# Turning the next unit's normalised rows in the unit ahead of it, in a twelve-stage decoder kernel

## What was changed

The transposes and the copy to `xnT` of a unit move into the unit ahead of it, behind the last reading of `xnT` there, into a PSUM bank that is free at that place; two new semaphores (`turned`, `features`) carry them over the boundary. The unit's first projections wait for `features` only, not for the end of the unit ahead: `Entry` splits the wait into `early` (the weights) and `over` (the end of the unit ahead), and on TensorE `over` comes behind the first projections. ScalarE, VectorE and GpSimd still wait for the end of the unit ahead at their start. The units of the selective scan and of the last stage take no turned rows from ahead, as before, and the local attention's first layer now reads `xnT`. In most units VectorE and GpSimd make the normalised rows of the next unit later than before; banks are exchanged where that is needed. The diff, cut to the classes and to three kinds of units (the others follow the same pattern):

```diff
@@ -438,7 +438,7 @@
 
     def entry(self, ln, name, seg):
 
-        waits = [(ln.done, ln.finished)] if ln.finished else []
+        waits = []
...
         return waits
+
+
+class Entry:
+
+
+
+    def __init__(self, net, ln, seg, engines):
+        self.weights = {e: net.entry(ln, e, seg) for e in ENGINES}
+        self.done, self.finished, self.engines = ln.done, ln.finished, engines
+
+    def early(self, eng):
+        name = [e for e in ENGINES if eng in self.engines[e]][0]
+        for sem, n in self.weights[name]:
+            eng.wait_ge(sem, n)
+
+    def over(self, eng):
+        if self.finished:
+            eng.wait_ge(self.done, self.finished)
+
+    def __call__(self, eng):
+        self.over(eng)
+        self.early(eng)
...
-    def __init__(self, net, ln, k, row):
-        self.ln, self.k, self.x, self.xn, self.to_come = ln, k, net.x[:, row, :, :], ln.rows[k % 2], []
-        self.statistics, self.variance, self.deviation, self.normed = ln.normed
+
+    def __init__(self, net, ln, k, j, row):
+        self.ln, self.k, self.j, self.x, self.xn = ln, k, j, net.x[:, row, :, :], ln.rows[k % 2]
+        self.now, self.to_come = [], []
+        self.statistics, self.variance, self.deviation, self.normed, self.turned, self.features = ln.normed
...
-    def tensor(self, pe, s, bank):
-        for t in range(NT):
-            yield
-            self.wait(pe, t + 1)
-            last = pe.transpose(bank[:, tile(t)], self.xn[:, t, :], self.ln.net.w("ident"))
-        last.then_inc(*s.up("normT_in_psum"))
-
-    def vector(self, v):
+    def wait_features(self, eng):
+
+        eng.wait_ge(self.features, self.j + 1)
+
+    def wait_read(self, eng):
+
         for m in self.to_come:
+            if m.j is not None:
+                m.wait_features(eng)
+
+    def tensor(self, pe, bank, norms):
+        for m in norms:
+            if m.j is not None:
+                for t in range(NT):
+                    yield
+                    m.wait(pe, t + 1)
+                    last = pe.transpose(bank[:, tile(t)], m.xn[:, t, :], m.ln.net.w("ident"))
+                last.then_inc(m.turned, 1)
+
+    def scalar(self, act, bank, norms):
+        for m in norms:
+            if m.j is not None:
+                yield
+                act.wait_ge(m.turned, m.j + 1)
+                act.activation(m.ln.xnT[:, :], bank, ACT.Copy).then_inc(m.features, 1)
...
+    def means(self, v, norms):
+        for m in norms:
             ln = m.ln
...
             last.then_inc(m.variance, 1)
+
+    def apply(self, v, norms):
+        for m in norms:
+            ln = m.ln
...
+    def vector(self, v):
+        for norms in (self.now, self.to_come):
+            yield from self.means(v, norms)
+            yield from self.apply(v, norms)
+
     def gpsimd(self, g):
-        for m in self.to_come:
+        for m in [*self.now, *self.to_come]:
             ln = m.ln
             yield
             g.wait_ge(m.variance, m.k + 1)
...
@@ -761,15 +813,14 @@
     drop = sb("drop", [P, S2])
     value = vt[:, :] if wv else ctxtok
     scores = ps(1, 0, NT * S2).rearrange("p (t k) -> p t k", t=NT)
+    turn_bank = 0 if wo else 3
 
     def tensor(pe):
-        enter(pe)
+        enter.early(pe)
+        norm.wait_features(pe)
         pe.matmul(ps(1, 0, S2), w(wk), ctxT, start=True, stop=True).then_inc(*s.up("k_in_psum"))
         if wv:
             pe.matmul(ps(2)[0:S2, 0:D], ctxT, w(wv), start=True, stop=True).then_inc(*s.up("v_in_psum"))
-        yield from norm.tensor(pe, s, ps(0))
-        yield
-        pe.wait_ge(*s.at("normT_ready", 1))
         pe.matmul(ps(3), w(wq), ln.xnT[:, :], start=True, stop=True).then_inc(*s.up("q_in_psum"))
         yield
         pe.wait_ge(*s.at("q_ready", 1))
@@ -777,6 +828,9 @@
         for t in range(NT):
             last = pe.matmul(scores[:, t, :], qT[:, tile(t)], kT[:, :], start=True, stop=True)
...
         last.then_inc(*s.up("scores_in_psum"))
+        yield
+        enter.over(pe)
+        yield from norm.tensor(pe, ps(turn_bank), norm.to_come)
         yield
         if wv:
...
@@ -791,6 +845,7 @@
             pe.matmul(ps(3), value, aT[:, :], start=True, stop=True).then_inc(*s.up("o_in_psum"))
             yield
             pe.wait_ge(*s.at("oT_ready", 1))
+            norm.wait_read(pe)
             for t in range(NT):
...
@@ -807,7 +862,6 @@
             act.activation(kT[:, :], kT[:, :], ACT.Copy, scale=w(kd)).then_inc(*s.up("k_ready"))
         else:
             act.activation(kT[:, :], ps(1, 0, S2), ACT.Copy).then_inc(*s.up("k_ready"))
-        yield from norm_scalar(ln, s, act, ps(0))
         yield
...
@@ -820,6 +874,7 @@
         yield
         act.wait_ge(*s.at("aT_in_psum", 1))
         act.activation(aT[:, :], ps(2)[0:S2, :], ACT.Copy).then_inc(*s.up("aT_ready"))
+        yield from norm.scalar(act, ps(turn_bank), norm.to_come)
         yield
         if wo:
             act.wait_ge(*s.at("o_in_psum", 1))
...
@@ -832,7 +887,7 @@
     def vector(v):
         enter(v)
         st = ln.vec_steps
-        yield from norm.vector(v)
+        yield from norm.means(v, norm.to_come)
         yield
...
     def tensor(pe):
-        enter(pe)
-        yield from norm.tensor(pe, s, ps(0))
-        yield
-        pe.wait_ge(*s.at("normT_ready", 1))
+        enter.early(pe)
+        norm.wait_features(pe)
         for t in range(NT):
             last = pe.matmul(ps(3)[:, E * t:E * t + E], ln.xnT[:, tile(t)], w("m1_wg"), start=True, stop=True)
         last.then_inc(*s.up("logits_in_psum"))
+        yield
+        enter.over(pe)
 
...
                     last.then_inc(*s.up("expert_in_psum"))
+        yield from norm.tensor(pe, ps(0), norm.to_come)
+        yield
+        pe.wait_ge(*s.at("bias_added", 2))
...
     def scalar(act):
         enter(act)
-        yield from norm_scalar(ln, s, act, ps(0))
...
+        yield from norm.scalar(act, ps(0), norm.to_come)
...
     def gpsimd(g):
         enter(g)
@@ -1638,6 +1707,8 @@
                     yield from choice()
                 if e >= 1:
                     yield from add(i, e - 1)
+                if i == 0 and e == 3:
+                    yield from norm.vector(v)
...
     def tensor(pe):
-        enter(pe)
-        yield from norm.tensor(pe, s, ps(0))
-        yield
-        pe.wait_ge(*s.at("normT_ready", 1))
+        enter.early(pe)
+        norm.wait_features(pe)
         pe.matmul(ps(1), w("a2_wk"), ln.xnT[:, :], start=True, stop=True)
         pe.matmul(ps(2), w("a2_wks"), ln.xnT[:, :], start=True, stop=True).then_inc(*s.up("k_in_psum"))
         for t in range(NT):
             last = pe.matmul(ps(3)[:, tile(t)], ln.xnT[:, tile(t)], w("a2_wv"), start=True, stop=True)
         last.then_inc(*s.up("v_in_psum"))
+        yield
+        enter.over(pe)
         for j in range(J):
             last = pe.matmul(ps(0)[0:32, 3 * j:3 * j + 3], ln.xnT[:, 32 * j:32 * j + 32], w("a2_wg"), start=True, stop=True)
         last.then_inc(*s.up("gates32_in_psum"))
...
@@ -1812,6 +1883,7 @@
                 yield from scores(i)
             if i >= 6:
                 yield from values(i - 6)
+        yield from norm.tensor(pe, ps(1), norm.to_come)
         yield
         pe.wait_ge(*s.at("o_ready", NG))
         for t in range(NT):
...
                     yield from shift(g)
+            if i == J:
+                yield from norm.means(v, norm.to_come)
             if i % GR == 0 and GR <= i <= J:
                 yield from weigh(i // GR - 1)
+            if i == J:
+                yield from norm.apply(v, norm.to_come)
             if i >= 9 and i % GR == 1:
                 yield from pick(i // GR - 2)
         st.link(v.tensor_tensor(x, x, bc(w("a2_bo"), NT), ALU.add))
...
     def tensor(pe):
-        enter(pe)
-        yield from norm.tensor(pe, s, ps(0))
-        yield
-        pe.wait_ge(*s.at("normT_ready", 1))
...
+        enter.early(pe)
+        norm.wait_features(pe)
         for t in range(NT):
             last = pe.matmul(ps(1)[:, E * t:E * t + E], ln.xnT[:, tile(t)], w("m2_wg"), start=True, stop=True)
         last.then_inc(*s.up("logits_in_psum"))
         for c in range(C):
             yield
+            if c == 2:
+                enter.over(pe)
             if c == 3:
                 pe.wait_ge(*s.at("logits_ready", 1))
             pe.matmul(ps(hidden_bank[c]), w("m2_wd", c * P, (c + 1) * P), ln.xnT[:, :], start=True, stop=True)\
               .then_inc(*s.up("hidden_in_psum"))
         yield
+        pe.wait_ge(*s.at("hidden_ready", 3))
+        yield from norm.tensor(pe, ps(0), norm.to_come)
+        yield
         pe.wait_ge(*s.at("gate_ready", 1))
         pe.wait_ge(*s.at("hidden_ready", C))
         for t in range(NT):
@@ -2061,6 +2140,7 @@
         last.then_inc(*s.up("gateT_in_psum"))
         yield
         pe.wait_ge(*s.at("gateT_ready", 1))
+        norm.wait_read(pe)
         for c in range(C):
             pe.matmul(ps(spread_bank[c]), w("pairpick", c * P, (c + 1) * P), gateT[:, :], start=True, stop=True)\
```

(58 more changed lines are left out.)

76 lines of the change are left out of this document (42 added, 34 removed).

## What the kernel has to compute

```python
def _layernorm(x, axis=-1, eps=1e-05):
    m = jnp.mean(x, axis=axis, keepdims=True)
    v = jnp.var(x, axis=axis, keepdims=True)
    return (x - m) / jnp.sqrt(v + eps)
...
    x = x + _L0_attn_ref(_layernorm(x, axis=-1), L0_attn_Wq, ...)
    x = x + _L0_xattn_ref(_layernorm(x, axis=-1), ctx_1024, ctx_1024, ...)
    x = x + _L0_ffn_ref(_layernorm(x, axis=-1), L0_ffn_wqkv, ...)
    ...
    x = x + _L3_ffn_ref(_layernorm(x, axis=-1), L3_ffn_w_gate, L3_ffn_w_up, L3_ffn_w_down)
```

## Baseline

| quantity | before |
|---|---|
| time, median of 3 (lowest to highest) | 2509.95 us (2505.46 to 2511.8) |
| time of the profiled execution | 2501.56 us |
| its span | 2499.8 us |
| mean granted TensorE clock | 0.825 of full speed |
| TensorE matmul busy | 1946.5 us (78%) |
| VectorE busy | 1644.7 us (66%) |
| ScalarE busy | 1030.2 us (41%) |
| GpSimd busy | 584.6 us (23%) |

### Profiler output for the unedited kernel

The page is one execution under the profiler, slowest core; times in us unless marked ns, Lnnn a source line. Parts: engine busy times, 40 slices in busy tenths (PEclk is TensorE's granted clock), DMA queues, the critical chain, the costliest instruction groups (busy, mean ns, idle before and its releaser), DMA issues. The chain is left out here.

```text
span 2499.8 us, 31121 instructions
## 1 busy us (share of the span) xinstructions
PE 1946.5 (78%) x11378; PEld 1099.6 (44%) x11378; DVE 1644.7 (66%) x3698; ACT 1030.2 (41%) x1610; POOL 584.6 (23%) x520
## 2 busy tenths in 40 slices
PE   4787887878787877799899767778876766689973
PEld 2453634445363232367676545555532222233321
DVE  6666657575666454453536797895469998985566
ACT  1236464564644343343333223233245345334561
POOL 0003323241321010010001353531025534631000
PEclk8888999999898677899999778866567776798975
DMA  4002122130302000000000000000000000000000
GB/s 158 1 1 64 35 52 47 26 72 18 81 1 88 1 1 1 1 22 1 1 1 1 1 1 1 1 1 1 0 0 1 0 0 0 0 1 1 1 5 13
DMA packets 19223, 43.77 MB, mean 18 GB/s; under 512 B 5323, under 2 KB 7935, under 8 KB 18175
## 3 DMA queue, kind: packets, MB, share of 16 engines
q1 hardware_dynamic: 19071, 41.78, 5.9%
HBM read 16.59 MB, written 1.05 MB: 7 GB/s over the span
## 5 line engine op out<-in xcount | busy, mean ns | idle before, releaser
L2185 PE MATMUL lane_banks<-l_attn_lane_hc,base 128*128 128x512 f32 x256 | 176.8, 809 | 98.4 <-DVE l_attn_lane_hc L2336 98.4
L2261 POOL TENSOR_TENSOR l_attn_lane_u<-l_attn_lane_xp,l_attn_lane_bn 128x512 f32<-128x512 f32 x128 | 177.1, 1409 | 207.7 <-ACT l_attn_lane_bn L2237 203.5
L2327 DVE TENSOR_TENSOR_SCAN l_attn_lane_h<-l_attn_lane_da,l_attn_lane_u 128x512 f32<-128x512 f32 x128 | 187.4, 1493 | 7.7 <-POOL l_attn_lane_u L2261 3.9
L1577 ACT ACTIVATE l_ffn_lane_hT<-lane_banks,weights 128x512 f32<-128x512 f32 x128 | 88.0, 687 | 153.3 <-PE lane_banks L1533 153.0
L543 POOL TENSOR_SCALAR lane_next_rstd<-lane_next_mv 128x4 f32<-128x4 f32 x48 | 12.1, 253 | 587.3 <-DVE lane_next_mv L529 587.2
L1385 ACT ACTIVATE l_attn_lane_ex<-lane_banks 128x1024 f32<-128x1024 f32 (+3 forms) x128 | 87.2, 702 | 139.9 <-PE lane_banks L1343 139.6
L2185 PEld LDWEIGHTS lane_banks<-l_attn_lane_hc,base 128*128 128x128 f32 x256 | 57.6, 246 | 178.9 <-DVE l_attn_lane_hc L2336 139.6
L1555 PEld LDWEIGHTS lane_banks<-weights,l_ffn_lane_hT 128*128 128x128 f32 x1024 | 121.4, 193 | 24.3 <-issue 21.1
L1623 DVE SCALAR_TENSOR_TENSOR l_ffn_lane_eo<-lane_banks,l_ffn_lane_sel,l_ffn_lane_eo 128x128 f32<-128x128 f32 x224 | 63.0, 344 | 103.9 <-PE lane_banks L1555 103.5
L1555 PE MATMUL lane_banks<-weights,l_ffn_lane_hT 128*128 128x128 f32 x1024 | 124.2, 278 | 5.6 <-DVE l_ffn_lane_eo L1623 4.4
L2237 ACT ACTIVATE l_attn_lane_bn<-lane_banks 128x512 f32<-128x512 f32 x64 | 38.0, 595 | 203.5 <-PE lane_banks L2179 200.8
(11 more groups left out here) (528 smaller groups left out, 4699.4 us busy)
## 6 DMA issues: line engine op xcount, KB each, us to landing
f_attn_lane_work<-f_attn_lane_work SPq DMA_DIRECT2D x256, 64.0 KB, 2.0
weights<-packed SPq DMA_DIRECT2D x1, 4564.5 KB, 19.5
f_attn_lane_vb<-f_attn_lane_va SPq DMA_DIRECT2D x8, 512.0 KB, 4.5
f_attn_lane_vb<-f_attn_lane_va SPq DMA_DIRECT2D x8, 384.0 KB, 5.9
weights<-packed SPq DMA_DIRECT2D x1, 2320.0 KB, 8.5
weights<-packed SPq DMA_DIRECT2D x1, 2091.0 KB, 12.9
out<-x SPq DMA_DIRECT2D x4, 256.0 KB, 2.2
weights<-packed SPq DMA_DIRECT2D x1, 897.0 KB, 9.1
```

Of the source, the lines that this page charges most:

```text
L1577: act.activation(hT[:, n % 2, c, :], ps(c), ACT.Relu, bias=w("m1_b1", b, b + 1)).then_inc(*s.up("hidden_ready"))
L2185: pe.matmul(ps(2 + c), w("ident"), hc[:, c, :], start=(n == 1), stop=(n == NS)).then_inc(*s.up("state_added"))
L2261: g.tensor_tensor(u[:, i % 3, :], dtx[:, c, :], bn[:, n % 2, :], ALU.mult).then_inc(*s.up("u_ready"))
L2327: v.tensor_tensor_scan(h[:, c, :], da[:, i % 3, :], u[:, i % 3, :], 0.0, ALU.mult, ALU.add).then_inc(*s.up("scanned"))
```

## A guess before measuring

The prediction took TensorE to bound some stretches and VectorE others. Of 32 us TensorE idle time at boundaries (15.7 us plus some 16 us), about half returns: 16 us, or 0.6%, giving 2494 us, between 2466 and 2520 us.

## On the chip

Run time went down by 0.78%.

The changed kernel takes 2488.6 us (median of 5, 2484.5 to 2491.68) against 2505.58 us (2503.78 to 2511.8) for the kernel before: a ratio of 0.9922, 95% interval 0.9903 to 0.9941, or 17.0 us less. The profiled execution's span went from 2499.8 to 2482.7 us at the same mean granted clock (0.825 and 0.824).

A forecast was written before the change was run, and what follows sets the result against it.

The forecast's parts named there:

- TensorE's idle time at the boundaries comes back, about half of 32 us: At unit boundaries: TensorE idles 15.7 us ahead of transposes, some 16 us behind copies; about half returns, 16 us.
- four transposes and a copy, 1.7 us each: At 18 boundaries per lane: the chain loses four 0.273 us transposes and a 0.597 us copy, at most 31 us.
- the order is dealt anew, and TensorE waits for the later rows in the middle of units: Mid-unit waits: 25 us on TensorE's path against 10 us gained, 2525 us; chance of slower by over 0.3%: 0.20.

## Looking back

### Why the time came out as predicted, and why not for the predicted reason

**The time.** The forecast was 2494 us, 0.6% faster; it took 2488.6 us against 2505.58 us, 0.8% faster. Direction and size came out as forecast. That is luck rather than the forecast's working, as the rest of this part shows.

**"TensorE's idle time at the boundaries comes back, about half of 32 us."** The 32 us were a misreading: they add the idle time of the weight loads to that of the matmuls, which overlap. TensorE's matmuls had waited 7.3 us for the last additions ahead of the transposes and 10.1 us for the copies, 17.4 us in all. Nearly all of it went, not half: 0.7 us for a copy is left. But 9.6 us of new waits for normalised rows stand in the middle of units, and as the sum for the kernel the step failed: TensorE was idle for 553.3 us before and for 554.2 us after. The prediction added boundary waits as if nothing behind them moved. Idle time in the expert stage fell from 16.3 to 5.7 us, and the scan's rose from 397.00 - 276.06 = 120.9 to 410.00 - 275.85 = 134.2 us.

**Which waits end a chain.** The prediction took all boundaries alike, four transposes and a copy, 1.7 us each. One kind was worth more, the start of an expert unit. At one of the four the gate's logits reached VectorE 4.9 us after the addition of the unit ahead, now 0.03 us after it, and the choice of experts ended 14.5 us after it, now 7.1 us. TensorE is busy for 94% of that stage before and 98% after, so what it does not wait is time. Of its 10.6 us less idle time there, the wait for the choice is 3.0 us and the waits for VectorE's sums of the experts' outputs 4.7 us. The wait for the choice stood in four orders of the kernel before and in none of the changed kernel, and it was gone too with the later vector work alone, with TensorE's early start taken out, and with the vector work put back to the start of the units, the rest of the change kept. The waits for the sums were 6.3 us with the later vector work alone and 6.9 us without the early start, against 5.6 us before and 0.9 us after; with the vector work put back they were 0.9 us. TensorE's idle time in the stage, 16.3 us before and 5.7 us after, was 10.6, 10.5 and 6.9 us in these three kernels: the rows turned ahead and the early start give most of it only together. The stage went from 277.6 to 265.3 us, and over four orders of both kernels from a mean of 278.0 to 266.9 us.

**The rival: "the order is dealt anew, and TensorE waits for the later rows in the middle of units".** The waits for rows were small (9.6 us beside the kernel's first). But the order was the larger half of the story. The kernel before with nothing changed but the hop, the time that the list schedule assumes from a signal to the wait that it ends, took 2474.97, 2493.05 and 2539.95 us in place of some 2505; the changed kernel 2464.1, 2510.27 and 2524.98 us. At the same assumed hop the changed kernel was faster by 15.0, 17.0 and 29.0 us in three pairs and slower by 35.3 us in the fourth. The prediction gave this rival one time, 2525 us, and took the forecast for the change's own worth.

**The main cause of the measured 17.0 us.** The largest piece is the expert stage, 12.3 us shorter because TensorE waits 10.6 us less there for VectorE's choice of experts, for its sums and for the work behind them. This part is the change's own: TensorE's idle time in the stage is shorter in all four orders, by 4.0 to 11.3 us, 8.7 us in the mean, and the stage itself in three of them. But it is not the net gain. The change pays in the first stage, 4.6 us longer here and 3.8 to 7.8 us in all four orders, where projections that are ready early go ahead of the other lane's last multiplications, and in the scan, 12.5 us longer here. On TensorE these gains and losses of idle time cancel; what is left is 18.0 us less busy time for the same matmuls, 10.6 us of it in the causal attention of the fourth stage (7.3 us shorter) and 6.8 us in the last cross attention (9.0 us shorter), where the granted clock was 0.78 for 0.76 and 0.90 for 0.89. This does not hold over orders: in the last cross attention the changed kernel had between 0.72 and 0.91 and took 171.0 to 212.1 us. So how large the net gain came out, 17.0 us, is this pair's order, and why the clock goes with the order was not found out. Whether the scan's loss, which shows in all four pairs with 5.8 to 18.6 us, is the change's own was not isolated, and whether the change gains in the mean over orders stays open: -6.4 us with a scatter of 28 us between four pairs.

### What to carry to other kernels

Where two independent streams share in-order engines in one fixed order, an edit can deal that order anew; before a gain of one per cent is credited to the edit, run both kernels over a few orders of the same work, and compare stages, not only totals. A shorter chain pays where the bounding engine really stands behind it, as in the expert stage here; work that becomes ready earlier can also take the engine from the other stream just as that one is about to end. Idle time of the weight loads and of the matmuls overlaps, so one of the two is to be summed, not both. A part's worth can't be read from the total of a run in which a later stage happened to run at another clock.

### What the runs showed of the hardware

In the last cross attention the time goes with the granted clock of TensorE, which is at one of its two levels, 1.2 or 2.4 GHz: the changed kernel took 171.0 us there at a mean of 0.90, 194.0 us at 0.83 with TensorE's early start taken out, and 212.1 us at 0.72 with an assumed hop of 0.16 us, with 11.4 us of idle time on TensorE in the first and the last of these. The Trainium skill, "TensorE: Matmul & The Clock Gate", in "Part 1: The HAM clock gate (the "warmup" mystery)", lists two states of the clock, 1.2 GHz and 2.4 GHz; the 20 us windows at 0.50 and at 1.00 agree. The Trainium skill says there, too, that "the default state is throttled, and activity releases the throttle"; here, with an assumed hop of 0.16 us, the clock stayed at 0.50 over 20 us in which the record shows TensorE busy for 20.00 us, so busy time as the record counts it did not release it. What came just before the fall, in the changed kernel with an assumed hop of 0.16 us, is a short wait for VectorE:

```profile
2245.60 0.66 PE L2526 MATMUL lane_banks<-base,l_xattn_lane_oS 128*128 128x128 f32 x4
2247.58 1.96 PE L2485 MATMUL lane_banks<-l_xattn_lane_km,l_xattn_lane_operands 32*128 32x308 f32 x8 [1.32 <-DVE l_xattn_lane_mp L2613]
```

The kernel after has such a wait, 1.31 us, between the same two lines and keeps the full clock:

```profile
2258.54 0.66 PE L2526 MATMUL lane_banks<-base,l_xattn_lane_oS 128*128 128x128 f32 x4
2260.51 0.53 PE L2485 MATMUL lane_banks<-l_xattn_lane_km,l_xattn_lane_operands 32*128 32x308 f32 x2 [1.31 <-DVE l_xattn_lane_mp L2613]
```

So one wait of one length was met both ways, and why the clock fell in the one and not in the other was not found out.
